# Attention and expert layer on one core: norms in token order, a second weighing in three passes, and a reordered front

## The chip, the cores and the metric

One core of a Trainium2 chip runs the whole program in one launch. The metric is the device time of that launch in microseconds (us).

## The reference

Everything is float32: attention with 16 query heads on 4 key heads over 1024 tokens, then a layer of 2 shared and 32 routed experts.

```python
# T=1024, D=256, H=16, KVH=4, HD=128, G=4, CAP=50
q = rmsnorm((x @ wq.T) per head, q_gamma); k = rmsnorm((x @ wk.T) per head, k_gamma); v = x @ wv.T
attn = CAP * tanh((q @ k.T) * HD**-0.5 / CAP), causal, softmax over keys
x = layernorm(x + concat(attn @ v) @ wo.T)
# 2 shared experts (mean) + 32 routed, hidden 176, relu, softmax router, top 6 renormalised
x = layernorm(x + shared(x) + sum_e gate_e * expert_e(x))
```

## The kernel before

The program is written out per engine: each engine has its own instruction list, in order, and the lists are joined by semaphores (`signal`). What an engine does next is therefore fixed by hand; an instruction that waits holds all behind it on that engine.

**Two ways to multiply.** A product of float32 operands goes either as one f32 matmul (two records in the trace) or split (`split3`): each operand is stored as a rounded part `hi` (a copy by ScalarE, type fp32r) and the rest `lo` (a subtraction by VectorE, helper `lo`, L733), and three fp32r passes hi*hi, lo*hi, hi*lo add up in PSUM. All matmuls of attention go through `accumulate` (L1150).

**Heads.** Attention runs over 16 heads, 5 steps each (`HEAD_STEPS`). Step n: `score` (three passes), `tanh` and `exp` on ScalarE, `mask` on VectorE, then `weigh`, the product of the values with the probabilities into `o_ps`. Steps 0, 1, 3, 4 have 1024 columns, step 2 has 512. Only steps in `PARTED` are weighed in three passes, and none of the last head (`is_parted`); that needs `prob_hi_part` on ScalarE (right after `exp(n + 1)`) and `prob_lo_part` on VectorE. The loop over n on TensorE is score(n+3), early(n), weigh(n), late(n); `early` and `late` carry the projection of q two heads ahead, transposes and the output projection. VectorE also adds the probabilities up (`add`, L812 and L823), and in some heads splits weights or keys; the heads 1, 5 and 9 split the next group's wq.

**Norms.** A unit is one head of k (j = -4 to -1) or q (j = 0 to 15). `leave_unit` on ScalarE takes it out of PSUM twice, as Square (L484) and as a copy scaled by gamma (L488). TensorE transposes the squares (`turn_squares`, L1190), VectorE sums them (`square_sum`, L739) into `q_sum`, `variance` (L746) follows, POOL takes the power -0.5 (L448) into `q_rinv`, 128 x 8, one column for each tile of 128 tokens. It has to come back as one value for each token on every partition. In the front TensorE does this (`spread`, L1208, into PSUM). In the heads SP writes `q_rinv` to DRAM (L384), waits, and reads it broadcast to all partitions into `rinv_all` (L388), 1024 values in the order (partition, tile); `normalise` (L762) reads them 8 elements apart.

**Front.** Before head 0 come six units, `FRONT` = -4, 0, 1, -3, -2, -1, and v in four parts (`project_v`), as f32 matmuls on raw weights and xT. Two PSUM slots (`score_ps`) take them in turn, so each must be emptied by ScalarE (`leave_front`, `v_copy`) before the next but one. Two pairs of buffers hold squares and raw values, by t % 2. x is split late in the front (`x_hi_part`, `x_lo_part`), wq too; both are first needed for unit 2 in head 0. The first DMAs are wkv[0] (512 KB, all of k's weights), x in two halves of 512 KB, gammas, wq, wkv[1] (v), wo, res.

Of the kernel before, what the change touches and what calls it, by code (L numbers as in the profile page):

```python
# [53 lines left out]
PARTED = (3,)  # L54
# [12 lines left out]
UNITS = FRONT + tuple(range(2, H))  # L67

# [81 lines left out]
def layer(nc, dram):  # L150
    with ExitStack() as ctx:
# [35 lines left out]

        xT = prob_sum[:].rearrange("p a b c -> p a (b c)")

        def square_of(t):  # L190

            return prob[:, 1, :] if t < len(FRONT) and t % 2 else q_square[:]

        def raw_of(t):
            return prob[:, 2, :] if t < len(FRONT) and t % 2 else q_raw[:]

        def before(t):

            return t - 2 if t < len(FRONT) else t - 1
# [23 lines left out]
        wkv_in = [signal(f"w{n}_in", unit=16) for n in "kv"]  # L223
# [126 lines left out]
        def _(sp):  # L350
            sp.dma_start(wkv[0], dram["wkv"][0]).then_inc(wkv_in[0].sem, 16)
# [5 lines left out]
            sp.dma_start(wkv[1], dram["wkv"][1]).then_inc(wkv_in[1].sem, 16)  # L357
            sp.dma_start(wo_raw[:], dram["wo"][0]).then_inc(wo_in.sem, 16)
# [12 lines left out]
            for j in range(2, H):  # L371
# [12 lines left out]
                sp.dma_start(dram["rinv"][u % 2], q_rinv[:]).then_inc(rinv_out.sem, 16)  # L384
# [3 lines left out]
                sp.dma_start(rinv_all[:], dram["rinv"][u % 2].rearrange("p i -> (p i)").partition_broadcast(P)  # L388
# [85 lines left out]
        def _(act):  # L474
            act.wait_ge(gammas_in.sem, gammas_in.at(0))

            def leave_unit(j, b, src):
# [48 lines left out]

            def wo_hi_part(g):
# [13 lines left out]
            def exp(n):  # L541
# [48 lines left out]

            leave_front(-4, 0)
            leave_front(0, 1)
            leave_front(1, 2)
# [5 lines left out]
            v_copy(1, 4)  # L599
            for b in range(NB):  # L600
# [980 lines left out]
```

## Time and profile before

| | us |
|---|---|
| median of 3 runs | 695.91 (692.61 to 697.28) |
| profiled execution, its time | 693.76 |
| its span, first to last instruction | 691.8 |
| TensorE busy | 663.6 (96%) |
| VectorE busy | 510.5 (74%) |
| ScalarE busy | 374.1 (54%) |
| POOL busy | 61.3 (9%) |

The span goes from the first to the last instruction; the time has a little around it. The busy time is an average over stages: the front ends at about 65 us, the heads go on to about 395 us, the experts follow. A group of matmuls can show a longer busy time than it adds, since records overlap; the distance from one start to the next tells what a product costs.

### The profile page before, as it was taken

How to read it: one execution, taken by the hardware profiler on the slowest of the kernel's cores; microseconds unless marked ns; L12 is line 12 of the kernel's file. 1: busy time of each engine (PE TensorE's matmuls, PEld its weight loads, DVE VectorE, ACT ScalarE, POOL GpSimd, SP SyncE). 2: the span in 40 equal slices, each digit the busy share in tenths (PEclk: the TensorE clock that was granted, in tenths of full speed). 3: DMA queues.
4: the chain of work that ended last, by engine and by line, in shares of the span. 5: the costliest groups of instructions: out<-in, count | busy, mean ns of one | idle time of the engine just before them, and what ended most of it. 6: DMA issues, size and time to landing. Idle time of an engine off the chain costs nothing.

```text
span 691.8 us, 9769 instructions
## 1 busy us (share of the span) xinstructions
PE 663.6 (96%) x3182; PEld 520.1 (75%) x3182; DVE 510.5 (74%) x1009; ACT 374.1 (54%) x467; POOL 61.3 (9%) x44
## 2 busy tenths in 40 slices
PE   5997999999999999999999979999999999999994
PEld 2546787787877888777887767888888888888873
DVE  0536599999898998989989848666666666666665
ACT  2465877767777677776666434434333333334332
POOL 0301111011110111101110114000000000000001
PEclk9999999999999999999999989999999999999998
DMA  6001100011010100011020000211111111111101
GB/s 243 0 1 32 61 31 32 32 61 32 32 32 30 62 32 32 0 31 32 32 64 3 9 1 23 62 53 53 45 45 45 45 45 48 55 48 45 45 23 62
DMA packets 22547, 28.77 MB, mean 42 GB/s; under 512 B 4720, under 2 KB 18928, under 8 KB 22512
## 3 DMA queue, kind: packets, MB, share of 16 engines
q1 hardware_dynamic: 22512, 28.32, 13.0%
q8 instruction: 19, 0.31, 0.2%
q14 instruction: 16, 0.13, 0.1%
HBM read 27.21 MB, written 1.11 MB: 41 GB/s over the span
## 4 chain that ended last, share of the span: by engine, by line
PE 92%; DVE 4%; issue 1%; DMA 1%; POOL 1%; ACT 1%; ACTq 0%; SPq 0%; DVEq 0%
PE psum_attn L1150 68%; PE psum_attn L1447 18%; PE psum_attn L1190 4%; DMA prob_sum<-in_xT 1%; POOL q_rinv L448 1%; PE psum_attn L1208 1%; PE psum_attn L1474 0%; DVE q_sum L739 0%; DVE prob_sum L1137 0%; DVE stats L984 0%; DVE x_lo L1032 0%; ACT v_all L655 0%; DVE q_square L1089 0%; DVE v_all L1085 0%; PE psum_attn L1520 0%
## 5 line engine op out<-in xcount | busy, mean ns | idle before, releaser
L689 ACT ACTIVATE capped<-psum_attn,b 128x1024 f32<-128x1024 f32 x44 | 49.1, 1115 | 145.0 <-PE psum_attn L1150 145.0
L1021 DVE TENSOR_TENSOR qT_lo<-prob,qT_hi 128x1024 fp32r<-128x1024 f32 x44 | 53.9, 1225 | 78.1 <-ACT qT_hi L700 78.1
L1150 PE MATMUL psum_attn<-prob,v_all 128*128 128x512 f32 (+3 forms) x324 | 108.9, 467 | 0.0
L1150 PE MATMUL psum_attn<-x_hi,wq_hi 128*128 128x512 f32 x244 | 100.9, 413 | 4.6 <-DVE x_lo L1032 4.6
L538 ACT ACTIVATE capped<-psum_attn 128x1024 f32<-128x1024 f32 (+1 forms) x80 | 75.2, 940 | 55.4 <-PE psum_attn L1150 55.2
L1150 PE MATMUL psum_attn<-x_lo,wq_hi 128*128 128x512 f32 x244 | 96.1, 394 | 0.0
L1150 PE MATMUL psum_attn<-x_hi,wq_lo 128*128 128x512 f32 x244 | 95.8, 392 | 0.0
L558 ACT ACTIVATE prob<-capped 128x1024 f32<-128x1024 f32 (+1 forms) x80 | 77.4, 968 | 13.8 <-DVE capped L796 13.8
L1447 PE MATMUL psum_attn<-qT_hi,wq_hi 128*128 128x512 f32 x188 | 74.3, 395 | 0.6 <-DVE qT_lo L1021 0.6
L1447 PE MATMUL psum_attn<-qT_lo,wq_hi 128*128 128x512 f32 x188 | 74.3, 395 | 0.0
L1447 PE MATMUL psum_attn<-qT_hi,wq_lo 128*128 128x512 f32 x188 | 74.0, 394 | 0.0
L1150 PE MATMUL psum_attn<-qT_hi,kT_hi 128*128 128x512 f32 x192 | 73.3, 382 | 0.1
L448 POOL TENSOR_TENSOR q_rinv<-q_var,minus_half 128x8 f32<-128x8 f32 x20 | 45.8, 2289 | 308.4 <-DVE q_var L746 308.4
L1150 PEld LDWEIGHTS psum_attn<-prob,v_all 128*128 128x128 f32 x324 | 52.9, 190 | 25.8 <-issue 23.5
L1150 PE MATMUL psum_attn<-qT_lo,kT_hi 128*128 128x512 f32 x192 | 66.5, 346 | 0.0
L1150 PE MATMUL psum_attn<-qT_hi,kT_lo 128*128 128x512 f32 x192 | 66.4, 346 | 0.0
L812 DVE TENSOR_TENSOR prob_sum<-prob_sum,prob 128x128 f32<-128x128 f32 (+3 forms) x125 | 63.7, 509 | 2.7
L1150 PEld LDWEIGHTS psum_attn<-x_hi,wq_hi 128*128 128x128 f32 x244 | 46.2, 189 | 17.9 <-DVE x_lo L1032 5.1
L853 DVE SCALAR_TENSOR_TENSOR res<-psum_attn,inv_sum,res 128x256 f32<-128x256 f32 x128 | 54.5, 476 | 6.7 <-PE psum_attn L1150 6.6
L1150 PEld LDWEIGHTS psum_attn<-x_hi,wq_lo 128*128 128x128 f32 x244 | 46.3, 190 | 11.3
L1150 PEld LDWEIGHTS psum_attn<-x_lo,wq_hi 128*128 128x128 f32 x244 | 46.1, 189 | 10.1
L1015 DVE TENSOR_TENSOR prob<-capped 128x1024 f32<-128x1024 f32 x43 | 52.4, 1218 | 0.0
(145 smaller groups left out, 1160.4 us busy)
## 6 DMA issues: line engine op xcount, KB each, us to landing
wq_raw<-in_w SPq DMA_DIRECT2D x95, 128.0 KB, 2.1
rinv_all<-rinv SPq DMA_DIRECT2D x14, 512.0 KB, 3.6
wq_raw<-in_wq SPq DMA_DIRECT2D x4, 512.0 KB, 3.4
wo_raw<-in_wo SPq DMA_DIRECT2D x4, 512.0 KB, 3.3
capped<-in_wkv SPq DMA_DIRECT2D x2, 512.0 KB, 5.9
prob_sum<-in_xT SPq DMA_DIRECT2D x2, 512.0 KB, 7.3
res<-in_x SPq DMA_DIRECT2D x1, 1024.0 KB, 10.5
out_x<-v_all SPq DMA_DIRECT2D x2, 512.0 KB, 3.3
```

The lines of the kernel that those rows point to most:

```text
L448: nc.gpsimd.tensor_tensor(q_rinv[:], q_var[:], minus_half[:], ALU.pow).then_inc(q_rinv_done.sem, 1)
L538: nc.scalar.activation(capped[:, n % 3, 0:w], score_ps[n % 2][:, 0:w], ACT.Tanh, scale=SCALE / CAP).then_inc(tanh_done.sem, 1)
L558: nc.scalar.activation(prob[:, n % 3, 0:w], capped[:, n % 3, 0:w], ACT.Exp, scale=CAP).then_inc(exp_done.sem, 1)
L689: nc.scalar.activation(hidden[:, s, :], slot[s], ACT.Relu, bias=bias).then_inc(relu_done.sem, 1)
L812: op = nc.vector.tensor_tensor(to, to, one, ALU.add)
L853: last = nc.vector.scalar_tensor_tensor(out=res[:, i, :], in0=bank[:, k * D:(k + 1) * D], scalar=inv_sum[:, h % 2, i:i + 1], in1=res[:, i, ...
L1015: nc.vector.tensor_tensor(gated[:, s, :], hidden[:, s, :], gatesT[:], ALU.mult).then_inc(gate_done.sem, 1)
L1021: nc.vector.tensor_tensor(h_lo[:, s, :], gated[:, s, :], f32(h_hi[:, s, :]), ALU.subtract).then_inc(h_split.sem, 1)
L1150: mm = nc.tensor.matmul(out, stationary, moving, start=first and j == 0, stop=final and j == len(passes) - 1, skip_group_check=True)
L1190: mm = nc.tensor.transpose(out[:, i * P:(i + 1) * P], rows[:, i * P:(i + 1) * P], ident[:])
L1208: mm = nc.tensor.transpose(rinv_of(t, b)[:, i * P:(i + 1) * P], q_rinv[:, b * HALF + i:b * HALF + i + 1].broadcast_to([P, P]), ident[:])
L1447: mm = nc.tensor.matmul(yT[d][b], stationary, moving, start=step == 0 and j == 0, stop=False, skip_group_check=True)
```

## The change

- `PARTED` goes from (3,) to (1, 3): step 1 too is weighed in three passes.
- The DRAM buffer of the norms is (2, NB, P, HALF) instead of (2, P, NT). The Square in the heads is stored so that tile i holds the tokens 4c + i; so the transposed sums, written as rows of 4 values for each half, lie in token order, and `normalise` reads and writes contiguously. The Square writes with 128 elements between neighbours. The write to DRAM has pieces of 4 values instead of 8.
- In the front v, the k units -3, -2, -1 and q unit 1 go in three passes; units -4 and 0 stay f32. For that wkv is split (into `oT_hi`, `oT_lo`, `prob_hi`, `prob_lo`), x and wq are split at its beginning, and three pairs of buffers replace two, with the waits that follow.
- The first DMA brings only the weights of unit -4 (128 KB); the rest of wkv[0] comes after wkv[1].
- The orders of the front on TensorE, ScalarE and VectorE change.

```diff
-PARTED = (3,)
+PARTED = (1, 3)
+FRONT_PAIR = (0, 1, 2, 1, 2, 0)
+FRONT_BEFORE = (None, None, None, 1, 2, 0)
...
+        wkv_hi = [w.rearrange("p (c k) -> p c k", c=DC) for w in (oT_hi[:, 0, :], prob_hi[:])]
+        wkv_lo = [w.rearrange("p (c k) -> p c k", c=DC) for w in (oT_lo[:, 0, :], prob_lo[:])]
+        squares = q_square[:], prob[:, 1, :], prob[:, 0, :]
+        raws = q_raw[:], prob[:, 2, :], capped[:, 2, :]
...
-            return rinv_all[:].rearrange("p (c i) -> p i c", i=NT)[:, b * HALF:(b + 1) * HALF, :]
+            return rinv_all[:, b * QB:(b + 1) * QB]
...
@@ sync
-            sp.dma_start(wkv[0], dram["wkv"][0]).then_inc(wkv_in[0].sem, 16)
+            sp.dma_start(wkv[0][:, :, 0:HD], dram["wkv"][0][:, :, 0:HD]).then_inc(wk0_in.sem, 16)
...
             sp.dma_start(wkv[1], dram["wkv"][1]).then_inc(wkv_in[1].sem, 16)
+            sp.dma_start(wkv[0][:, :, HD:], dram["wkv"][0][:, :, HD:]).then_inc(wkv_in[0].sem, 16)
...
-                sp.dma_start(dram["rinv"][u % 2], q_rinv[:]).then_inc(rinv_out.sem, 16)
+                sp.dma_start(dram["rinv"][u % 2].rearrange("b p i -> p b i"),
+                             q_rinv[:].rearrange("p (b i) -> p b i", b=NB)).then_inc(rinv_out.sem, 16)
...
-                sp.dma_start(rinv_all[:], dram["rinv"][u % 2].rearrange("p i -> (p i)").partition_broadcast(P)
+                sp.dma_start(rinv_all[:], dram["rinv"][u % 2].rearrange("b p i -> (b p i)").partition_broadcast(P)
@@ scalar
-                if t >= 2:
+                if before(t) is not None:
                     act.wait_ge(q_turned.sem, q_turned.at(NB * before(t) + b))
-                nc.scalar.activation(square_of(t)[:, cols], src, ACT.Square).then_inc(q_squared.sem, 1)
-                if t >= 2:
+                square, whole = square_of(t)[:, cols], src
+                if t >= len(FRONT):
+                    square = square.rearrange("p (i c) -> p c i", i=HALF)
+                    whole = src.rearrange("p (c i) -> p c i", i=HALF)
+                nc.scalar.activation(square, whole, ACT.Square).then_inc(q_squared.sem, 1)
+                if before(t) is not None:
                     act.wait_ge(q_normed.sem, q_normed.at(NB * before(t) + b))
...
+            def wkv_hi_part(n):
+                act.wait_ge(wkv_in[n].sem, wkv_in[n].at(0))
+                first = 0 if n else HD
+                nc.scalar.activation(wkv_hi[n][:, :, first:], wkv[n][:, :, first:], ACT.Copy).then_inc(wkv_hi_done.sem, 1)
...
+                if n == 2:
+                    act.wait_ge(q_normed.sem, q_normed.at(NB * 4 + 1))
...
-                if n == 1:
-                    act.wait_ge(q_turned.sem, q_turned.at(NB * (len(FRONT) - 1) + 1))
+                if n < 2:
+                    act.wait_ge(q_turned.sem, q_turned.at(NB * (4 - n) + 1))
                 if n == 2:
-                    act.wait_ge(q_normed.sem, q_normed.at(NB * (len(FRONT) - 1) + 1))
+                    act.wait_ge(q_normed.sem, q_normed.at(NB * 3 + 1))
...
+            for b in range(NB):
+                x_hi_part(b)
+            act.wait_ge(gammas_in.sem, gammas_in.at(0))
             leave_front(-4, 0)
+            wq_hi_part(0)
             leave_front(0, 1)
+            wkv_hi_part(1)
             leave_front(1, 2)
...
             v_copy(1, 4)
+            wkv_hi_part(0)
+            v_copy(2, 5)
             for b in range(NB):
                 q_hi(1, b)
-            x_hi_part(0)
-            v_copy(2, 5)
-            x_hi_part(1)
             v_copy(3, 6)
...
-            wq_hi_part(0)
             tanh(0)
@@ vector
-                raw = raw_of(t)[:, cols]
-                if t >= len(FRONT):
-                    raw, to = (x.rearrange("p (i c) -> p i c", i=HALF) for x in (raw, to))
-                nc.vector.tensor_tensor(to, raw, rinv_of(t, b), ALU.mult).then_inc(q_normed.sem, 1)
+                nc.vector.tensor_tensor(to, raw_of(t)[:, cols], rinv_of(t, b), ALU.mult).then_inc(q_normed.sem, 1)
...
+            def wkv_lo_part(n):
+                dve.wait_ge(wkv_hi_done.sem, wkv_hi_done.at(1 - n))
+                first = 0 if n else HD
+                lo(wkv_lo[n][:, :, first:], wkv[n][:, :, first:], wkv_hi[n][:, :, first:]).then_inc(wkv_split.sem, 1)
...
+            for b in range(NB):
+                x_lo_part(b)
+            wq_lo_part(0)
+            wkv_lo_part(1)
             front_variance(0)
+            front_variance(1)
             norm_both(-4)
-            front_variance(1)
-            for b in range(NB):
-                k_lo(0, b)
             norm_both(0)
             front_variance(2)
             for b in range(NB):
+                k_lo(0, b)
+            for b in range(NB):
                 q_lo(0, b)
+            wkv_lo_part(0)
             norm_both(1)
             for b in range(NB):
                 q_lo(1, b)
             v_lo_part(0)
-            for b in range(NB):
-                x_lo_part(b)
             front_variance(3)
-            norm_both(-3)
             front_variance(4)
             dve.wait_ge(mask_made.sem, mask_made.at(0))
             mask(0)
+            norm_both(-3)
+            front_variance(5)
             norm_both(-2)
-            wq_lo_part(0)
-            front_variance(5)
...
@@ tensor
             def project(j, b, out):
...
+                if j in (-KVH, 0):
...
+                    whole = wq_raw if j == 0 else wkv[0]
+                    passes = [(whole[:, c, w], xT[:, c, cols]) for c in range(DC)]
+                else:
+                    if j < 0:
+                        pe.wait_ge(wkv_split.sem, wkv_split.at(1))
+                    else:
+                        pe.wait_ge(wq_split.sem, wq_split.at(j // G))
                     pe.wait_ge(x_split.sem, x_split.at(b))
-                if j < 2:
-                    passes = [(w[:, c, :], xT[:, c, cols]) for c in range(DC)]
-                else:
-                    passes = [x for c in range(DC) for x in split3(wq_hi[:, c, w], wq_lo[:, c, w],
+                    passes = [x for c in range(DC) for x in split3(parts[0][:, c, w], parts[1][:, c, w],
                                                                    x_hi[:, c, cols], x_lo[:, c, cols])]
...
-                pe.wait_ge(wkv_in[1].sem, wkv_in[1].at(0))
+                pe.wait_ge(wkv_split.sem, wkv_split.at(0))
+                pe.wait_ge(x_split.sem, x_split.at(1))
...
-                                    [(xT[:, c, tok], wkv[1][:, c, :]) for c in range(DC)])
+                        x for c in range(DC) for x in split3(x_hi[:, c, tok], x_lo[:, c, tok],
+                                                             wkv_hi[1][:, c, :], wkv_lo[1][:, c, :])])
```

TensorE's order in the front afterwards (`front_spread(t)` is spread of both halves, `free(t)` a wait until ScalarE has copied unit t out):

```
project_front(-4, 0); project_front(0, 1); front_squares(0); free(0)
project_front(1, 2); front_squares(1); free(1)
project_v(0, 3); front_spread(0); free(2); project_v(1, 4); front_spread(1); front_squares(2)
v_copied(0); project_v(2, 5); v_copied(1); project_v(3, 6); front_spread(2)
v_copied(2); project_front(-3, 7); v_copied(3); project_front(-2, 8); front_squares(3); free(3)
project_front(-1, 9); front_squares(4); free(4); score(0); front_spread(3)
front_squares(5); free(5); score(1); front_spread(4); score(2); front_spread(5)
```

Before, each front_spread stood directly behind the next projection or score, and score(2) behind spread(5).

## Rows read from the trace of the kernel before

**Rows 1.** Page, part 1: busy us (share of the span), instructions.
```profile
PE 663.6 (96%) x3182; PEld 520.1 (75%) x3182; DVE 510.5 (74%) x1009; ACT 374.1 (54%) x467; POOL 61.3 (9%) x44
```

**Rows 2.** Busy time by stretch: length, PE, PEld, DVE, ACT, POOL, clock, DMA.
```profile
42.00:64.10 22.10, 17.55 (x83) 11.17 (x82) 11.49 (x19) 11.52 (x18) 4.91 (x3) 1.00 0.08 24
...
159.88:181.31 21.43, 21.43 (x116) 17.18 (x115) 19.29 (x39) 15.70 (x22) 2.54 (x1) 1.00 0.08 26
181.31:202.84 21.53, 21.53 (x115) 17.09 (x115) 20.23 (x40) 15.49 (x21) 2.54 (x1) 1.00 0.15 50
```

**Rows 3.** Timeline of TensorE in one head: start, busy, what.
```profile
163.40 0.39 PE L1150 MATMUL psum_attn<-prob_hi,v_hi 128*128 128x512 f32 x1
...
164.79 0.28 PE L1150 MATMUL psum_attn<-wo_hi,oT_hi 128*128 128x256 f32 x1
...
176.99 1.88 PE L1150 MATMUL psum_attn<-prob,v_all 128*128 128x512 f32 x4
178.71 0.60 PE L1190 MATMUL psum_attn<-ident,prob_sum 128*128 128x128 f32 x4
```

**Rows 4.** Timeline of VectorE in the same head.
```profile
160.73 1.22 DVE L733 TENSOR_TENSOR prob_lo<-prob,prob_hi 128x1024 fp32r<-128x1024 f32 x1
...
169.27 2.28 DVE L762 TENSOR_TENSOR q_norm<-q_raw,rinv_all 128x512 f32<-128x512 f32 x2
...
174.85 0.68 DVE L823 TENSOR_TENSOR prob_sum<-prob 128x512 f32<-128x512 f32 x1
...
177.19 0.69 DVE L739 TENSOR_REDUCE q_sum<-psum_attn 128x4 f32<-128x512 f32 x1 [0.45 <-PE psum_attn L1190]
```

**Rows 5.** Timeline of ScalarE in the same head.
```profile
169.30 0.60 ACT L579 ACTIVATE oT_hi<-psum_attn 128x512 fp32r<-128x512 f32 x1 [1.33 <-PE psum_attn L1150]
...
172.09 0.60 ACT L484 ACTIVATE q_square<-psum_attn 128x512 f32<-128x512 f32 x1 [0.37 <-PE psum_attn L1150]
...
175.20 0.60 ACT L484 ACTIVATE q_square<-psum_attn 128x512 f32<-128x512 f32 x1 [0.48 <-PE psum_attn L1150]
...
176.75 1.02 ACT L538 ACTIVATE capped<-psum_attn 128x1024 f32<-128x1024 f32 x1 [0.38 <-PE psum_attn L1150]
...
179.28 1.06 ACT L567 ACTIVATE prob_hi<-prob 128x1024 fp32r<-128x1024 f32 x1
```

**Rows 6.** Timeline of POOL and SP in the same head, and the DMA view's landing time.
```profile
160.90 2.54 POOL L448 TENSOR_TENSOR q_rinv<-q_var,minus_half 128x8 f32<-128x8 f32 x1 [18.89 <-DVE q_var L746]
...
165.07 0.32 SPq L388 DMA_DIRECT2D rinv_all<-rinv  x1
...
rinv_all<-rinv SPq DMA_DIRECT2D x14, 512.0 KB, 3.6
```

**Rows 7.** Groups of VectorE by line and shape: busy us, mean ns, idle before.
```profile
L762 DVE TENSOR_TENSOR q_norm<-q_raw,rinv_all 128x512 f32<-128x512 f32 x28 | 31.4, 1162 | 2.7 <-DMA rinv_all<-rinv 2.7
...
L762 DVE TENSOR_TENSOR q_norm<-q_raw,psum_attn 128x512 f32<-128x512 f32 x2 | 1.3, 684 | 1.6 <-PE psum_attn L1208 1.6
```

**Rows 8.** The chain that ended last, its pieces in the front: start, us.
```profile
1.20 6.99 DMA prob_sum<-in_xT
...
34.19 13.73 PE psum_attn L1150 x32
```

**Rows 9.** Timeline of the front: TensorE's start and last holes, and POOL.
```profile
8.33 6.54 PE L1150 MATMUL psum_attn<-prob_sum,capped 128*128 128x512 f32 x8 [8.33 <-DMA prob_sum<-in_xT]
...
14.71 3.60 PE L1150 MATMUL psum_attn<-prob_sum,wq_raw 128*128 128x512 f32 x8
...
57.17 1.09 PE L1208 MATMUL psum_attn<-ident,q_rinv 128*128 128x128 f32 x8 [1.63 <-POOL q_rinv L448]
...
61.76 1.64 POOL L448 TENSOR_TENSOR q_rinv<-q_var,minus_half 128x8 f32<-128x8 f32 x1 [4.64 <-DVE q_var L746]
63.45 1.09 PE L1208 MATMUL psum_attn<-ident,q_rinv 128*128 128x128 f32 x8 [2.92 <-POOL q_rinv L448]
...
65.09 0.39 PE L1150 MATMUL psum_attn<-qT_hi,kT_hi 128*128 128x512 f32 x1
```

More of the change, by code:

```diff
@@ L185, in layer @@
         wkv = [capped[:, n, :].rearrange("p (c k) -> p c k", c=DC) for n in range(2)]
+        wkv_hi = [w.rearrange("p (c k) -> p c k", c=DC) for w in (oT_hi[:, 0, :], prob_hi[:])]
+        wkv_lo = [w.rearrange("p (c k) -> p c k", c=DC) for w in (oT_lo[:, 0, :], prob_lo[:])]
         xT = prob_sum[:].rearrange("p a b c -> p a (b c)")
+        squares = q_square[:], prob[:, 1, :], prob[:, 0, :]
+        raws = q_raw[:], prob[:, 2, :], capped[:, 2, :]
         def square_of(t):
-            return prob[:, 1, :] if t < len(FRONT) and t % 2 else q_square[:]
+            return squares[FRONT_PAIR[t] if t < len(FRONT) else 0]
         def raw_of(t):
-            return prob[:, 2, :] if t < len(FRONT) and t % 2 else q_raw[:]
+            return raws[FRONT_PAIR[t] if t < len(FRONT) else 0]
         def before(t):
-            return t - 2 if t < len(FRONT) else t - 1
+            return FRONT_BEFORE[t] if t < len(FRONT) else t - 1
         psum = ctx.enter_context(nc.psum_tensor("psum_attn", [P, 8, 512], F32))
@@ L1349, in late, with front_spread, free @@
                     project_out(h - 1, 1, 1, late_ps)
+            def front_spread(t):
+                for b in range(NB):
+                    spread(t, b)
+            def free(t):
+                pe.wait_ge(q_copied.sem, q_copied.at(NB * t + 1))
             project_front(-4, 0)
@@ L1353, in _ @@
             front_squares(0)
-            pe.wait_ge(q_copied.sem, q_copied.at(NB * 0 + 1))
+            free(0)
             project_front(1, 2)
-            for b in range(NB):
-                spread(0, b)
             front_squares(1)
-            pe.wait_ge(q_copied.sem, q_copied.at(NB * 1 + 1))
+            free(1)
             project_v(0, 3)
-            for b in range(NB):
-                spread(1, b)
+            front_spread(0)
+            free(2)
+            project_v(1, 4)
+            front_spread(1)
             front_squares(2)
-            pe.wait_ge(q_copied.sem, q_copied.at(NB * 2 + 1))
-            project_v(1, 4)
-            for b in range(NB):
-                spread(2, b)
             pe.wait_ge(v_copied.sem, v_copied.at(0))
@@ L1371, in _ @@
             project_v(3, 6)
+            front_spread(2)
             pe.wait_ge(v_copied.sem, v_copied.at(2))
@@ L1376, in _ @@
             front_squares(3)
-            pe.wait_ge(q_copied.sem, q_copied.at(NB * 3 + 1))
+            free(3)
             project_front(-1, 9)
-            for b in range(NB):
-                spread(3, b)
             front_squares(4)
-            pe.wait_ge(q_copied.sem, q_copied.at(NB * 4 + 1))
+            free(4)
             score(0)
-            for b in range(NB):
-                spread(4, b)
+            front_spread(3)
             front_squares(5)
-            pe.wait_ge(q_copied.sem, q_copied.at(NB * 5 + 1))
+            free(5)
             score(1)
-            for b in range(NB):
-                spread(5, b)
+            front_spread(4)
             score(2)
+            front_spread(5)
             for n in range(STEPS):
@@ L1575 @@
         dram[name] = nc.dram_tensor(f"in_{name}", a.shape, F32, kind="ExternalInput").ap()
[L1576 removed]
+    dram["rinv"] = nc.dram_tensor("rinv", (2, NB, P, HALF), F32, kind="Internal").ap()
     dram["out"] = nc.dram_tensor("out_x", (T, D), F32, kind="ExternalOutput").ap()
```

25 lines of the change are left out of this document (11 added, 14 removed).

## The prediction

> **What bounds the kernel now.** I read the page's first part, then the busy times by stretch, then TensorE's timeline in one head, then what VectorE and ScalarE do beside it, and last the front. TensorE is busy 663.6 us of the span, 96% [rows 1]. The stretches say where the rest lies [rows 2]. From 42.00 to 64.10 TensorE works 17.55 of 22.10 us, so 4.55 are holes; in a head of the steady part (159.88 to 181.31, 21.43 us) it works all 21.43. So a head gets shorter only by TensorE having less to do, provided that nobody else fills up. VectorE is the next: 19.29 us in that head, and 20.23 of 21.53 in the one after it, which also splits weights of wq. ScalarE has 15.70 and 15.49. Two things decide the case: matrix work in the heads, with VectorE watched; and in the front both matrix work and holes.
>
> **Heads: two of five weighings split.** Step 1 is two products of 512 columns. In one f32 pass they take from 176.99 to 178.71, 1.72 us [rows 3]. Step 3, of the same size, is already in three passes: 163.40 to 164.79, 1.39 us [rows 3]. Saving 0.33 us a head. `is_parted` leaves out the last head, so 15 x 0.33 = 5.0 us, if TensorE stays the bound.
>
> What the split needs beside it: one conversion on ScalarE, 1.06 us [rows 5], and one subtraction on VectorE, 1.22 us [rows 4], both of 1024 elements as for step 3. ScalarE's falls behind exp(1), where ScalarE now sits idle for 1.33 us until 169.30 [rows 5]; cost nothing. The buffer's old reader is step 3 of the head before, done at 164.79. VectorE's subtraction stands behind add(0), ahead of add(1) at 174.85 [rows 4]. Put there, it runs from about 174.85 to 176.1 and the weighing wants it at 176.99: 0.9 us to spare even before the next item. Behind it in VectorE's queue are add(1), the q and k subtractions and the sum of squares at 177.19, which begins after an idle 0.45 [rows 4].
>
> **Heads: norms in token order.** `normalise` takes 1162 ns with the interleaved norms of `rinv_all`, and 684 ns with contiguous ones in the front [rows 7]. The new layout makes every operand contiguous; I take 684 (the low bound of the gain is nothing, if the stride isn't the reason). That is 2 x 0.48 = 0.96 us less a head, ahead of prob_lo(1), so the subtraction would run from 173.9 to 175.1. VectorE's sum per head: 19.29 + 1.22 - 0.96 = 19.55 against a head of 21.10; in the heads that split wq 20.49 of about 21.2. Tight there: 0.7 us of idle in all is left to catch up in, where now 1.3 is. I take no loss, and as its bound 0.3 us (half of the 0.6 that goes) in each of the three such heads, 0.9.
>
> The price of the layout is paid at the Square on ScalarE, whose output now goes out 128 elements apart. No row has a strided write by ScalarE. Below it costs nothing (about 0.60 us as in [rows 5]); above, by the nearest row, VectorE's strided read (1162 against 684, 1.7 times), about 1.0. I take 1.0, being nearest to that row. Two of them add 0.8 us a head; idle gaps of 0.37, 0.48 and 0.38 us stand at the two Squares and the tanh after them [rows 5], and exp(2) and tanh(4) which follow are wanted by TensorE microseconds later. ScalarE comes to 15.70 + 1.06 + 0.8 = 17.6 of 21.10. Cost nothing. The Trainium skill (SBUF — State Buffer, section "Door 1: The DMA port swizzle") says that SBUF has lines of 16 bytes and that every access crossing to a new line pays; by it the read of `rinv_all`, 32 bytes apart, had to be slow, with which the two normalise rows agree, and the Square's write, 512 bytes apart, must pay too, which no run here shows yet. By that rule the sum stays what it is unless the penalty is much larger than on the read; that case is a rival below.
>
> The round trip through DRAM: POOL ends the power at 163.44, the broadcast is issued at 165.07 and lands 3.6 us later, 168.7 [rows 6]; VectorE takes it at 169.27 [rows 4]: 0.6 to spare. Twice the pieces, of 16 bytes, in a 4 KB write: between nothing and a doubling of the 1.6 us. I take 0.1. Doubled, VectorE would start 1.0 late, of which the shorter normalise gives back 0.96. Nothing.
>
> Heads: -5.0 us (bounds -5.0 and about -1).
>
> **Front: what it removes.** In the front an f32 product of 512 columns is two records; 32 of them take 13.73 us [rows 8], 0.86 us a product. In three passes it is 1.39 / 2 = 0.70 us [rows 3]. Sixteen products of v and four each of q unit 1 and three k units, 32 in all, change: 32 x 0.165 = 5.3 us of matrix time less. Units -4 and 0 stay f32.
>
> **Front: the start.** TensorE waits for x until 8.33 [rows 9]; the chain has the transfer of x for 6.99 us from 1.20 [rows 8]. In that time 1024 KB, wkv[0] and the first half of x, had to land, 146 KB/us. 384 KB less ahead of x is 2.6 us at this rate, 1.2 if x was kept back by all that flows beside it. I take 1.8: start at 6.5. The first eight records then take 6.38 us (8.33 to 14.71), the next eight under 3.6 [rows 9], twice the pace, as the engine's levels of 1.2 and 2.4 GHz would give, though the granted clock shows no change. I let the slow stretch be as long as before, so the start gains 1.8 and no more.
>
> **Front: the holes.** I followed the new orders by hand, each 1024-element conversion 1.05 on ScalarE and 1.22 on VectorE, a pair of sums and variance 1.5, a power 1.65 [rows 9], a pair of normalises 1.3, eight transposes 0.87, two Squares with their copies 2.2. TensorE starts at 6.5, ends units -4 and 0 and the first squares at about 17.2, unit 1 at 20.0. Then it waits for the sums of unit -4: VectorE has wkv_lo of v in front of them, which waits for wkv_hi, behind both `leave_front` on ScalarE; TensorE goes on at about 20.7. A hole of 0.7 to 0.9 that was not there. v in parts, the spreads of units -4 and 0 and the squares of unit 1 are done at about 29.9: POOL's powers and the k weights lie behind this. v 2 and 3, spread(2), units -3, -2, -1 with their squares: score(0) at about 46.3. The tightest cover is v_copy(3), which stands behind q_hi(1) on ScalarE, done at 38.9 for a unit that wants its bank at 39.0. The end is a chain as now: tanh(0), mask, norm(-3), sums(5) on VectorE, POOL, spread(5). Now the holes there are 1.63 and 2.92 us [rows 9]; after, score(1) and score(2) stand inside the wait, and I get one hole of 1.9. A power beside a busy VectorE takes up to 2.54 [rows 6] instead of 1.64 [rows 9], so I add 0.4. Holes: 0.9 + 1.9 + 0.4 = 3.2 against some 5 now: -1.9. The three raw pairs and the conversions of x and wq ahead of everything cause no other wait, as these run beside the slow stretch.
>
> Front: -5.3 - 1.8 - 1.9 = -9.0 us. Step 3's scores, at 65.09 now [rows 9], begin at about 56. Bounds: -5 (no gain at the start, holes back) to -12.1 (with the slow stretch's whole 3.1 us saved).
>
> **Sum.** -5.0 - 9.0 = -14.0 us. The profiled execution has a span of 691.8 and took 693.76 us; so 677.8 and 679.8 for one like it. The three runs' median is 695.91, and with the profiled one their mean is near 695. I take a before of 695.3, between that and the median: 681.3 us.
>
> **Rivals.**
> VectorE becomes the bound in the heads: if the stride is not what made normalise slow, it has 20.5 us a head and 21.45 in the three that split wq, more than 21.10. For it: VectorE works 20.23 us in such a head already [rows 2]. Against: two contiguous operands in SBUF cost 0.68 at the other subtractions [rows 4, 7]. Then the heads give 1 instead of 5: 685.3. Chance 0.12.
> The front's conversions hold TensorE: k weights or v copies come late, or x comes no sooner. For it: ScalarE has four conversions more ahead of unit 1's copies (two of x, wq, wkv of v); against: they are 1.05 each and run while TensorE is slow. Gain of the front 5: 685.5. Chance 0.13.
> The slow stretch is shorter, as TensorE starts elsewhere in it: up to 3.1 more: 678.5. Chance 0.08.
> The other side: the Squares' scattered write. ScalarE has 15.70 + 1.06 = 16.8 us a head; two Squares of d instead of 0.6 fill 21.1 at d = 2.8. The front's 9 us are spent when 14 heads take 22.07, at d = 3.25; from there on the kernel is slower. At d = 3.5 a head is 22.56, and the time 695.3 - 9 + 14 x 1.13 = 702. It would show as TensorE waiting for tanh and prob. Against: no strided row is above 1.7 times. [...] Chance 0.03.
>
> **Numbers.** The forecast has 0.64. About 1% (7 us, to 689) is what a measurement of this kernel can tell from no change, its runs lying 4.7 us apart. The forecast, the third rival and most of the first two are beyond: faster 0.92, same 0.05, slower 0.03. The range takes 676 (most of the third rival, with the run-to-run spread) to 687 (the first two).
>
> **What would show it.** A head of 21.10 us with TensorE without holes, step 1's six passes in 1.39; normalise near 684 ns; the Square's duration (0.6 to 1.0); VectorE 19.5 a head; first product at 6.5; step 3's scores at 56; span 678. Wrong if a head stays at 21.4 (VectorE or ScalarE bound), if x lands at 8 again, or if holes above 4 us stand between 15 and 56.

## The result and the profile after

The changed kernel takes 684.12 us, median of 6 runs (679.79 to 686.57), beside 694.87 (692.61 to 697.28) for the kernel before in 6 runs: ratio 0.9845, 95% interval 0.9811 to 0.9878. The forecast was 681.3 us, range 676 to 687, and faster. The profiled execution took 685.38 us, its span is 683.6 (before 693.76 and 691.8): 8.2 us less where 14.0 were forecast.

Part 1 of the page of the changed kernel (`after`), which answers to [rows 1]:

```profile
PE 656.8 (96%) x3244; PEld 534.5 (78%) x3244; DVE 514.8 (75%) x1026; ACT 401.8 (59%) x484; POOL 61.1 (9%) x44
```

TensorE is still busy 96%, so this line cannot say where six microseconds stayed. Landmarks in TensorE's timeline can: P, the first product; U, the start of the second unit, eight records later; S, the first product of head 0's step 3, which forecast and [rows 9] follow; A, the first product of the last head's output projection, close to the end of attention; E, the end of the span. For the two profiled executions, in us:

| | P | U | S | A | E |
|---|---|---|---|---|---|
| before | 8.33 | 14.71 | 65.09 | 392.71 | 691.8 |
| after | 7.01 | 12.65 | 54.85 | 381.83 | 683.6 |

| stretch | before | after | measured | forecast |
|---|---|---|---|---|
| start, to U | 14.71 | 12.65 | -2.06 | -1.8 |
| front, U to S | 50.38 | 42.20 | -8.18 | -7.2 |
| heads, S to A | 327.62 | 326.98 | -0.64 | -5.0 |
| behind attention, A to E | 299.1 | 301.8 | +2.7 | 0 |

So the start and the front gave a little more than they should, the heads almost nothing, and the experts, which the change does not touch, took longer in this execution. The start came out near its sum by two misses that cancel: the first product came 1.3 us earlier where 1.8 were forecast, and the slow first eight records, taken as 6.38 us as before, took 5.64 (7.01 to 12.65). Two questions: where the 5 us of the heads are, and what the 2.7 are.

**The front after.** Timeline of TensorE, the rows that answer to [rows 9], with the first new hole:

```profile
7.01 5.80 PE L1182 MATMUL psum_attn<-prob_sum,capped 128*128 128x512 f32 x8 [7.01 <-DMA prob_sum<-in_xT]
12.65 3.60 PE L1182 MATMUL psum_attn<-prob_sum,wq_raw 128*128 128x512 f32 x8
...
20.33 1.25 PE L1228 MATMUL psum_attn<-ident,prob 128*128 128x128 f32 x8 [0.44 <-DVE q_sum L767]
...
54.01 1.09 PE L1246 MATMUL psum_attn<-ident,q_rinv 128*128 128x128 f32 x8 [1.44 <-POOL q_rinv L462]
54.85 0.48 PE L1182 MATMUL psum_attn<-qT_hi,kT_hi 128*128 128x512 f32 x1
```

The hole before the squares' transposes that the working foresaw is there, 0.44 us, and two holes for POOL's powers have become one, 1.44. The last row is step 3's first score, at 54.85, forecast for 56.

**An inner head after.** Busy time by stretch in two successive heads (columns as in [rows 2]); the second also splits wq:

```profile
149.22:170.32 21.10, 21.10 (x117) 17.55 (x117) 19.33 (x40) 17.37 (x23) 2.54 (x1) 1.00 0.09 26
170.32:191.52 21.20, 21.20 (x117) 17.47 (x117) 20.21 (x41) 17.35 (x22) 2.54 (x1) 1.00 0.20 51
```

21.10 us a head, to the hundredth what was forecast, TensorE without a hole, VectorE 19.3 to 20.2 of it. The head that splits wq went from 21.53 [rows 2] to 21.20, the same 0.33. Ten inner heads, from the group at 107.02 to that at 318.22, take 211.20 us; before they took 214.49 (117.03 to 331.52): 3.29 less, ten times 0.33. So in the inner heads nothing is lost. Behind the gain stand these groups by line and shape (as [rows 7]), VectorE's and ScalarE's:

```profile
L787 DVE TENSOR_TENSOR q_norm<-q_raw,rinv_all 128x512 f32<-128x512 f32 x28 | 18.0, 685 | 6.0 <-DMA rinv_all<-rinv 6.0
...
L501 ACT ACTIVATE q_square<-psum_attn 128x512 f32<-128x512 f32 x32 | 33.2, 1038 | 15.1 <-PE psum_attn L1182 15.1
```

Normalise fell from 1162 ns to 685. The 1038 ns of the Square is a mean over 32, and four of these lie in the front, still contiguous, at 0.60 us. The 27 scattered ones between 60 and 340 us take 29.74 us, 1.10 each, where it was 594 ns before: 1.8 times. ScalarE hides it. The Trainium skill's rule in SBUF — State Buffer (section "Door 1: The DMA port swizzle") is that an access pays for each line of 16 bytes it crosses to. The trace agrees with it for the write too now, 1.8 times here, beside 1.7 times for the read.

**Where the heads lost.** That leaves the heads at both ends. The holes of TensorE between 60 us and the end of attention are two:

```profile
81.51 0.50 PE L1182 MATMUL psum_attn<-prob_hi,v_hi 128*128 128x512 f32 x1 [0.64 <-DVE prob_lo L761]
...
355.13 0.50 PE L1182 MATMUL psum_attn<-prob_hi,v_hi 128*128 128x512 f32 x1 [1.75 <-DVE prob_lo L761]
```

The first is step 1 of head 1, the second step 1 of head 14, the last that is split. Both wait for exactly the subtraction that the change adds. (A group is a run of matmuls in the chain that ended last; the same one is taken in every head.) From S to the group at 107.02 the changed kernel takes 52.17 us, before 51.94 (65.09 to 117.03), though three split weighings lie in it (heads 0 to 2) that should save 0.99: 1.2 lost. Not all of it is the split's: without the split this stretch takes 52.18 us (e1) and 52.33 (e3), 0.2 to 0.4 more than before, for a reason that stays open. From the group at 318.22 to A it takes 63.61, before 61.19, where two (heads 13 and 14) should make it 60.53: 3.1 lost. Together with the inner heads, 3.29 - 0.23 - 2.42 = 0.64, the row of the table.

What VectorE does before the second hole, its timeline in head 14:

```profile
349.26 1.29 DVE L787 TENSOR_TENSOR q_norm<-q_raw,rinv_all 128x512 f32<-128x512 f32 x2 [0.47 <-DMA rinv_all<-rinv]
350.47 1.60 DVE L842 TENSOR_TENSOR prob_sum<-prob_sum,prob 128x512 f32<-128x512 f32 x3
352.00 0.68 DVE L860 TENSOR_TENSOR oT_lo<-psum_attn,oT_hi 128x512 fp32r<-128x512 f32 x1
352.60 0.41 DVE L826 TENSOR_TENSOR capped<-capped,causal 128x256 f32<-128x256 f32 x1
...
353.86 1.22 DVE L761 TENSOR_TENSOR prob_lo<-prob,prob_hi 128x1024 fp32r<-128x1024 f32 x1
```

The weighing could run at 353.4. VectorE waits 0.47 us for the norms, then normalises, then adds, subtracts and masks for 3.4 us, and only then makes `prob_lo`, to 355.08. In head 14 the projection two heads ahead no longer exists: TensorE's list is shorter and it comes to step 1 earlier, while VectorE has its whole list. The queue order that leaves room in an inner head leaves none here.

The trace of the kernel before shows this already. In head 14 its weighing of step 1 and VectorE's step-1 addition, the place where the subtraction was to be put, begin at:

```profile
366.84 1.92 PE L1150 MATMUL psum_attn<-prob,v_all 128*128 128x512 f32 x4
...
367.83 0.68 DVE L823 TENSOR_TENSOR prob_sum<-prob 128x512 f32<-128x512 f32 x1
```

The addition stands 1.0 us behind the weighing; in the inner head of [rows 3] and [rows 4] it stands 2.1 us ahead of it (174.85 and 176.99). With 1.22 us more for the subtraction and 0.96 less for normalise, an estimate from these rows is a subtraction that ends 1.25 us too late; the 0.47 us of waiting for the norms come on top, and 1.75 was measured.

Head 1 is another case, since its list on TensorE is a full one. There VectorE stands idle for the norms of unit 2, the first that come through DRAM:

```profile
75.65 1.29 DVE L787 TENSOR_TENSOR q_norm<-q_raw,rinv_all 128x512 f32<-128x512 f32 x2 [3.45 <-DMA rinv_all<-rinv]
```

Before, it was idle for 2.73 us at this place, which is all of the 2.7 in [rows 7]; then its queue follows without a gap up to `prob_lo`, which ends at 81.46.

The hole of head 14 is 1.75 us, not 3.1. The rest is the clock, by busy time by stretch behind it:

```profile
356.00:357.00 1.00, 1.00 (x4) 0.70 (x3) 1.00 (x3) 0.10 (x1) 0.00 (x0) 0.53 0.03 8
357.00:358.00 1.00, 1.00 (x6) 0.90 (x5) 0.96 (x4) 0.60 (x1) 0.00 (x0) 0.50 0.00 0
358.00:359.00 1.00, 1.00 (x4) 0.81 (x4) 0.97 (x3) 0.46 (x1) 0.00 (x0) 0.50 0.00 0
359.00:360.00 1.00, 1.00 (x7) 0.90 (x6) 1.00 (x2) 0.00 (x0) 0.00 (x0) 0.77 0.00 0
```

TensorE stood still, ran again from 355.13, and from 356 to over 359 has 0.50 of its clock, the level of 1.2 GHz. The rows of 355 to 356 and 360 to 361 have 1.00. Full speed less the granted share, added up over the four rows between, is 0.47 + 0.50 + 0.50 + 0.23 = 1.7 us. Hole and clock come to 3.45, a little more than the 3.1. A profile of e6 (below), whose heads are the same program, has the hole, 1.72 us, and the clock at 1.00 behind it:

```profile
357.53 0.50 PE L1182 MATMUL psum_attn<-prob_hi,v_hi 128*128 128x512 f32 x1 [1.72 <-DVE prob_lo L761]
```

From the same group to A it takes 61.98 us (320.65 to 382.63) where `after` takes 63.61. So of the 3.1 us the clock is 1.6 and the hole 1.5.

**Behind attention.** The same column, the granted clock, is 0.68 and 0.67 in the two stretches 390 to 400 and 400 to 410 us of this execution, 0.99 and 0.67 before. By the same sum 6.5 us are lost against 3.4, which is about the 2.7. Whether the change does that, a second profile of the same kernel must say (below).

### The profile page after: what moved, and what is told of

It is laid out like the page before. It is cut to its first block, busy times and chain, and to the rows that moved or that the text cites. A ratio compares the mean times of both kernels' runs of the same rounds, so it can differ in the third digit from the quotient of the medians.

```text
span 683.6 us, 9946 instructions
## 1 busy us (share of the span) xinstructions
PE 656.8 (96%) x3244; PEld 534.5 (78%) x3244; DVE 514.8 (75%) x1026; ACT 401.8 (59%) x484; POOL 61.1 (9%) x44
## 4 chain that ended last, share of the span: by engine, by line
PE 87%; DVE 6%; DMA 3%; ACT 1%; issue 1%; POOL 1%; SPq 0%; ACTq 0%; DVEq 0%
PE psum_attn L1182 63%; PE psum_attn L1487 18%; PE psum_attn L1228 4%; DMA rinv_all<-rinv 1%; POOL q_rinv L462 1%; DMA prob_sum<-in_xT 1%; PE psum_attn L1514 1%; PE psum_attn L1246 1%; DVE prob_lo L761 1%; DVE prob_sum L842 1%; DVE q_sum L767 0%; DMA rinv<-q_rinv 0%; DVE prob_sum L1169 0%; DVE stats L1016 0%; DVE x_lo L1064 0%
## 5 line engine op out<-in xcount | busy, mean ns | idle before, releaser
L1182 PE MATMUL psum_attn<-x_hi,wq_hi 128*128 128x512 f32 x248 | 103.8, 419 | 5.0 <-DVE x_lo L1064 4.9
L1182 PE MATMUL psum_attn<-x_lo,wq_hi 128*128 128x512 f32 x248 | 99.0, 399 | 0.0
L1182 PE MATMUL psum_attn<-x_hi,wq_lo 128*128 128x512 f32 x248 | 98.8, 398 | 0.0
L1182 PE MATMUL psum_attn<-prob,v_all 128*128 128x512 f32 (+3 forms) x264 | 80.7, 438 | 0.0
L1182 PEld LDWEIGHTS psum_attn<-x_hi,wq_hi 128*128 128x128 f32 x248 | 47.6, 192 | 18.5 <-DVE x_lo L1064 5.3
L1182 PEld LDWEIGHTS psum_attn<-prob,v_all 128*128 128x128 f32 x264 | 42.7, 190 | 18.5 <-issue 16.3
L1182 PEld LDWEIGHTS psum_attn<-x_hi,wq_lo 128*128 128x128 f32 x248 | 47.8, 193 | 11.6
L1182 PEld LDWEIGHTS psum_attn<-x_lo,wq_hi 128*128 128x128 f32 x248 | 47.7, 192 | 10.6
```

What stands on the lines that cost most here:

```text
L1182: mm = nc.tensor.matmul(out, stationary, moving, start=first and j == 0, stop=final and j == len(passes) - 1, skip_group_check=True)
```

## The experiments

Theory: the front gives all of the gain, and step 1's split gives nothing net since VectorE's subtraction is late in heads 1 and 14. Rivals: the layout (Square, the DMA's small pieces) costs what the split gains; or the split is worth its 5 us and what is missing is the clock. S to A is the measure for the heads, as it holds neither the start nor the experts. Two profiles of the changed kernel have 326.98 and 327.40 (`after` and e8), so 0.4 us can't be told from none; and of all profiles only these two have the clock's fall, 1.6 us, inside this stretch. Each ratio is to the kernel before on the same chip (7 runs each time; medians 693.33 for e1 to e4, 694.05 for e5 to e8, 694.29 for e9 and e10).

**e1: without the split of step 1.**

```diff
-PARTED = (1, 3)
+PARTED = (3,)
```

> The changed kernel with step 1 weighed in one f32 pass again. Theory (the split gives 0.33 us in each of 15 heads and costs two holes at the same step of heads 0 and 14, some 0.9 and 1.75 us, the second with a stretch at the lower clock behind it): a head is 21.43 us, no hole before the weighing of step 1 in either head, and the span is only 0.5 to 2 us above the changed kernel's 683.6. Rival (the split is worth its full 5 us and the missing time is elsewhere): the span is 5 us above, 688.6.

684.62 us, ratio 0.9869 [0.9814, 0.9923]; S to A 327.42 against 326.98 and 327.40 with the split. As the change has it, and with the clock's fall, the split of fifteen weighings brings nothing that can be told from none; where the clock stays up (e6, 325.47) it brings 2.0 us. The rival of 5 us falls. The span, forecast at 0.5 to 2 us above 683.6, is 680.3, as U came 0.9 us earlier (11.72) and A to E took 299.0 us instead of 301.8, neither of which the edit touches. This expectation and e4's speak of a hole in head 0; it is in head 1.

**e2: the old layout of the norms, with the split.** `normalise` reads 8 elements apart again, the Square writes contiguously, the DRAM buffer is (2, P, NT).

```diff
-            return rinv_all[:, b * QB:(b + 1) * QB]
+            return rinv_all[:].rearrange("p (c i) -> p i c", i=NT)[:, b * HALF:(b + 1) * HALF, :]
```

> The changed kernel with the norms in their old layout (Square contiguous, 8-value pieces to DRAM, normalise reading 8 elements apart). Theory (VectorE has room for 1.22 us more a head): heads stay at 21.10 to 21.2, in the three that split wq up to 21.5; VectorE works 20.3 us a head; the hole in head 14 grows by about 1 us, as two normalises of 1.16 stand ahead of prob_lo. Span +1 to +2.5. Rival (VectorE is the bound without the shorter normalise): heads of 21.4 and more, span +4 and more.

685.96 us, ratio 0.9884 [0.9828, 0.994]; S to A 328.02. The group of normalise, and all engines from 100 to 300 us, of e2 and then of the changed kernel:

```profile
L785 DVE TENSOR_TENSOR q_norm<-q_raw,rinv_all 128x512 f32<-128x512 f32 x28 | 31.7, 1177 | 2.5 <-DMA rinv_all<-rinv 2.5
...
100.00:300.00 200.00, 199.88 (x1094) 164.77 (x1093) 192.99 (x382) 156.26 (x202) 23.23 (x10) 1.00 0.10 33
```

```profile
100.00:300.00 200.00, 200.00 (x1103) 166.51 (x1102) 186.48 (x384) 164.09 (x203) 24.69 (x10) 1.00 0.11 33
```

VectorE is busy 193.0 of 200 us, and TensorE, which shows no holes, takes 21.31 us a head on average (106.58 to 340.99 is eleven heads), not the 21.1 to 21.2 that was expected: 0.19 of the split's 0.33 are gone. The matrix records overlap; what shows the loss is the waits of the weight loads, between 106 and 300 us four for VectorE's `prob_lo` (0.9 us) and three for `key_sum` (1.2 us). The hole in head 14 is 2.10 us, not 1 us longer as expected, and the span 681.4, not 1 to 2.5 above 683.6; the clock stays at 1.00 behind this hole. So the layout costs nothing net, it is what lets the split pay in inner heads.

**e3: both undone, the front alone.** The edits of e1 and e2 together.

> The kernel before with the new front alone (step 1 in one pass, norms in the old layout). Theory: the front gives 10.2 us as in the changed kernel, and nothing of it is lost later: step 3's scores of head 0 begin at 54.9, heads take 21.43, span 691.8 - 10.2 = 681.6, below the changed kernel's profiled 683.6. Rival (the end of attention is timed by something else, and the front's gain is partly given back there): span 684 or more.

683.64 us in 6 runs, ratio 0.9841 [0.9789, 0.9892], the same as the whole change's 0.9845. S to A is about 328.0, U to S 42.18. The four of its six executions with the clock at 0.991 or 0.992 have spans of 681.4 to 681.9, where 681.6 was forecast; the profiled one has 685.7 at 0.987. The gain of the change, as measured, is the gain of its front.

**e4: the subtraction first.** `prob_lo(n + 1)` stands at the beginning of step 0 in VectorE's list, ahead of the normalises, instead of behind `add(n)`. It waits for `prob_hi(n + 1)` alone, which is made early; nothing else is changed.

```diff
                 if i == 0:
+                    if n + 1 < STEPS and is_parted(n + 1):
+                        prob_lo_part(n + 1)
                     if 2 <= h + 1 < H:
                         normalise(h + 1, 0)
                         normalise(h + 1, 1)
...
                     add(n)
-                    if n + 1 < STEPS and is_parted(n + 1):
-                        prob_lo_part(n + 1)
```

> The changed kernel with prob_lo of step 1 put ahead of the two normalises, the additions and the mask in VectorE's order. Theory (both holes come from VectorE reaching prob_lo late, behind the normalises that wait for the norms' DMA): the holes in heads 0 and 14 go, step 1's weighing of head 14 follows its scores at once, the clock stays full there, span 683.6 - 0.9 - 1.75 - 1.5 = about 679.5. Rival (the wait moves to mask, exp or q's split behind it): the hole is back elsewhere in the same head, span within 1 us of 683.6.

680.15 us, ratio 0.9802 [0.9743, 0.9861]; S to A 323.81, that is 3.2 us less than the changed kernel in `after`, and 1.7 less than the same program in e6, where the clock did not fall. VectorE's timeline in head 14, and the one hole that TensorE has left there:

```profile
347.41 1.21 DVE L761 TENSOR_TENSOR prob_lo<-prob,prob_hi 128x1024 fp32r<-128x1024 f32 x1
348.54 1.28 DVE L787 TENSOR_TENSOR q_norm<-q_raw,rinv_all 128x512 f32<-128x512 f32 x2
...
354.56 0.47 PE L1182 MATMUL psum_attn<-qT_hi,kT_hi 128*128 128x512 f32 x1 [0.41 <-DVE qT_lo L761]
```

The subtraction now ends at 348.62 for a weighing that begins at 352.10, and its own 1.2 us lie partly where VectorE waited for the norms: all waits for `rinv_all` come to 0.9 us, in the changed kernel to 6.0. From 355 to 360 us the clock is 1.00. The hole of head 1 is gone too. This is the cause, shown from the other side: VectorE reaches the subtraction too late.

**e5: sums first in the front.** e4, and in the front the sums of unit -4 stand ahead of the subtraction that splits v's weights.

```diff
-            wkv_lo_part(1)
             front_variance(0)
+            wkv_lo_part(1)
             front_variance(1)
```

> prob_lo of step 1 first in its step, and in the front VectorE's sums of unit -4 ahead of the subtraction of v's weights. Theory (TensorE's early hole of about 0.5 us comes from that order; the front's end follows its matrix work): the second squares start at once behind unit 1, step 3's scores of head 0 begin 0.5 to 0.7 us earlier relative to the first product, span 676.7 against 677.3 with the lo-first order alone. Rival (v's weights are then late by the same amount, or the front ends by the chain tanh, mask, sums, power): the scores begin at the same distance, no gain.

679.34 us, ratio 0.9804 [0.9758, 0.9849]. The hole at 20.33 is gone; U to S is 41.36, 0.84 less than with it (0.5 to 0.7 were expected): the 0.44 in brackets is what the profile calls idle, the distance shows the whole price. S to A stays at 323.78.

**e6: all of k's weights first.** The changed kernel, but the remaining 384 KB of `wkv[0]` are sent right behind the first 128 KB, ahead of x.

```diff
             sp.dma_start(wkv[0][:, :, 0:HD], dram["wkv"][0][:, :, 0:HD]).then_inc(wk0_in.sem, 16)
+            sp.dma_start(wkv[0][:, :, HD:], dram["wkv"][0][:, :, HD:]).then_inc(wkv_in[0].sem, 16)
```

> The changed kernel with the rest of the k weights (384 KB) sent directly behind the first 128 KB, ahead of x, so that x comes behind the same bytes as before the change. Theory (the small first transfer is what lets x land early): the first product starts 1.3 to 1.9 us later, at about 8.3 instead of 7.0 or 6.5, and step 3's scores of head 0 by the same. Rival (x is kept back by everything in flight, not by what is ahead of it): starts at 7.0 to 7.3.

685.03 us, ratio 0.9867 [0.9809, 0.9924]. TensorE's first row:

```profile
8.58 6.57 PE L1182 MATMUL psum_attn<-prob_sum,capped 128*128 128x512 f32 x8 [8.58 <-DMA prob_sum<-in_xT]
```

P is 8.58 where the changed kernel has 7.01 and, profiled again, 6.98: the small first DMA is worth 1.6 us at the first product, 2.5 against the earliest (the other kernels with it start at 6.08 to 7.08). U to S, 42.17, doesn't care. S to A is 325.47, 1.5 and 1.9 us less than in the two other profiles of these heads: the hole of head 14 is there, the fall of the clock is not. With a step of 1.6 us against an interval of 8 us, the ratio alone would not have shown it.

**e7: the order of e4 with the norms of e2.**

> Old layout of the norms, but prob_lo of step 1 first in its step. Theory (the split needs VectorE to reach prob_lo in time, and the order alone does that in most heads; what stays is VectorE's sum, 20.5 us a head, 21.45 where wq is split): heads 21.1 to 21.2, those with wq 21.5, eleven heads in about 233 us against 234.4 with the order as changed; span 678 to 680. Rival (only the shorter normalise makes room, whatever the order): eleven heads again in 234.4 us.

683.84 us, ratio 0.9847 [0.9806, 0.9888]; S to A 326.92, 3.1 more than e4. Between 126.67 and 339.84 ten heads take 213.17, so 21.32 each, as in e2, with VectorE busy 192.1 of 200 us; between 106 and 300 us the loads of weights now wait 2.6 us for `key_sum`. The span is 682.4, where 678 to 680 were expected. So it came out as the rival had it: the order alone does not rescue the inner heads. S to A in the profiles without the clock's fall in head 14, in us, one profile each (two of the same kernel lay 0.4 apart):

| | norms old | norms new |
|---|---|---|
| no split of step 1 | 327.99 (e3) | 327.42 (e1) |
| split, order of the change | 328.02 (e2) | 325.47 (e6) |
| split, subtraction first | 326.92 (e7) | 323.81 (e4) |

With the old norms the split brings nothing, or 1.1 us with the new order; with the new norms it brings 2.0, and with the new order too 3.6. The fall of the clock takes 1.5 to 1.9 of the 2.0 away again.

**e8: the changed kernel again.**

> The changed kernel itself once more, on the same chip as the three others. Theory: front, heads of 21.10 us and the hole of about 1.75 us in head 14 come out the same; what moves between executions is the granted clock after attention, so the span is 678 to 680 where the mean clock is 0.990 or more and 683 to 685 where it is 0.985 or less. Rival (the low clock belongs to this kernel and its hole): the clock is low in most of its executions, 0.985 or less, and falls right behind the hole.

683.03 us, ratio 0.9851 [0.9814, 0.9888]; profiled span 680.9 where `after` had 683.6. P, U, S and A agree within 0.3 us (6.98, 12.35, 54.56, 381.96), the hole of head 14 is 1.89 and the clock falls behind it, 0.66 from 355 to 360 as in `after`. The difference is behind A: 298.9 instead of 301.8. Granted clock from 390 to 400 and from 400 to 410: 0.68 and 1.00, where `after` has 0.68 and 0.67. So the +2.7 in the table is not the change's: the same kernel has it or has it not. The fall behind the hole came in both these profiles and not in e6's.

**e9: no split in the end heads.** The changed kernel, its order as it is; step 1 stays in one f32 pass in heads 0 and 14.

```diff
-    return n % NSTEP in PARTED and n < STEPS - NSTEP
+    return n % NSTEP in PARTED and n < STEPS - NSTEP and n not in (1, NSTEP * (H - 2) + 1)
```

> The changed kernel, its orders untouched, with step 1 of heads 0 and 14 in one f32 pass again (13 heads split instead of 15). From step 3's scores of head 0 to the last head's output projection the kernel before takes 327.6 us and the changed one 327.0 to 327.4. Theory (the split is worth 0.33 us in each inner head and is lost in these two alone): 327.6 - 13 x 0.33 = 323.3, at most 324; no hole at step 1 of head 14; span about 677.5 to 679.5. Rival (VectorE is late for step 1 in the end heads because of the whole change, and the hole goes to the next wait): 326 or more.

681.59 us, ratio 0.9798 [0.9751, 0.9845]; S to A 324.07, where at most 324 was expected. By leaving two of fifteen weighings alone the kernel gains 2.9 us in S to A against `after`, 1.4 against e6. Head 0 has no hole, so its part in this edit tests nothing; the edit was meant for both holes and reaches only that of head 14. 13 x 0.33 = 4.3 off 327.62 is 323.3, and the hole of head 1, whose step 1 is still split, makes most of the rest:

```profile
82.41 0.50 PE L1181 MATMUL psum_attn<-prob_hi,v_hi 128*128 128x512 f32 x1 [0.60 <-DVE prob_lo L760]
```

So the loss in head 14 belongs to the split there, not to a slow end of attention whatever is done.

**e10: a version on top.** e5, with `q_lo(h + 1, 0)` ahead of `add(n)` in step 1, for the 0.41 us that e4 has left.

> prob_lo first, the sums first in the front, and q's subtraction ahead of step 1's addition. Theory (the hole of 0.41 us that is left in head 14 waits for q's subtraction behind that addition): this hole goes too, the stretch from step 3's scores of head 0 to the last output projection is 323.4 instead of 323.8 us. Rival (it waits for ScalarE's conversion of q, not for VectorE's order): 323.8 as before.

677.69 us (677.04 to 680.69), ratio 0.9766 [0.9722, 0.981]; S to A 323.59. Its hole in head 14:

```profile
356.48 0.38 PE L1182 MATMUL psum_attn<-wo_hi,oT_hi 128*128 128x256 f32 x1 [0.53 <-DVE key_sum L866]
```

The 0.41 before the scores went, 0.53 came before the output projection: VectorE is now what counts in head 14, and the order only chooses who waits; 0.2 us are left of it. This is the best version, ahead of the kernel before by 2.3% (1.9 to 2.8) and of the changed one (0.9851 in e8) by about 0.9%. By the landmarks e4's move is 1.7 us of the difference to the changed kernel, 3.2 with the clock that falls in head 14, e5's is 0.84 and e10's own 0.2. The rest of the 0.9% lies behind attention, where A to E is 297.9 us here and 298.9 and 301.8 in the two profiles of the changed kernel, and may be chance.

## Why the prediction came out as it did

**Right.** The direction, and its ground: TensorE bounds the kernel, and less matrix work shortens it. The front: -10.2 us with the start, for -9.0. Most of its sizes held: first product 7.01 for 6.5; 32 products in three passes; the early hole, 0.44, together with what it costs 0.84, for 0.7 to 0.9. The holes at the end were put too high: 2.3 forecast (1.9 and 0.4 for a slower power), 1.44 measured, which is most of the 1.2 us that start and front gave beyond the sum. In the start luck helped: 0.5 us too much was claimed for x, and the slow stretch, let "as long as before", gave 0.7 back. An inner head, 21.10 us; normalise 685 ns for 684; the scattered Square 1.10 us for "about 1.0"; ScalarE's additional work without effect. Neither large rival came in the form in which it was written: VectorE is not the bound of an inner head (e2 and e7 show that without the shorter normalise it would have been, at 21.3 us a head), and the front's conversions held nothing but the early hole.

**The step that failed.** "Put there, it runs from about 174.85 to 176.1 and the weighing wants it at 176.99: 0.9 us to spare", multiplied by fifteen. The cover was read in one inner head and carried to all. It holds there: in head 2 of the changed kernel the subtraction ends at 102.14 and the weighing begins at 102.97. In head 1, where the norms land late, TensorE waits 0.64 us, in head 14 1.75, and there the clock adds 1.6. The heads gave 0.6 us and not 5.0, and 2.2 where the clock did not fall (e6); e4 and e9 give back 3.2 and 2.9, or 1.7 and 1.4 without the clock's part. The bound taken for this, 0.9 us in the three heads that split wq, was looked for in the wrong heads: those gain their 0.33 like the others (21.53 to 21.20). That the clock could fall behind a hole in the heads stands in no term of the sum.

**A smaller one.** The round trip through DRAM: "Twice the pieces ... I take 0.1. Doubled ... Nothing." From the issue of the write to that of the broadcast SP takes 1.56 to 3.25 us in the changed kernel's fourteen units, in the old layout 1.40 nearly always (1.60 and 1.78 once each in the kernel before); the broadcast then lands after 3.7 to 4.1 us, by the median of each run, instead of 3.5 or 3.6. The long writes fell in inner heads, where, as the working had it, nothing came of them. In head 1 the landing, 4.13 us, is in the chain of waits that leads to the hole; but e2 has that hole too, 0.6 us, with the quicker landing and the longer normalise, and no run tried the transfer by itself.

**The total.** In medians the kernels lie 10.75 us apart where the sum was 14.0. The heads lack 4.4, the start and front have 1.2 too much; that gives 10.8. These terms are from two profiled executions that lie 8.2 us apart, and executions of the changed kernel differ by 6.8 us, so the close agreement is chance. Two times of the rivals are a little off their own terms: front 5 and heads 5 give 685.3, not 685.5, and 3.1 us more gives 678.2, not 678.5. The range held the time, as it reached to cases in which the heads give 1 us; the likeliest case, with 5, did not come. That 684.1 lies in it is partly luck.

**Open.** Why the clock falls behind a hole of 1.75 and 1.89 us and not behind one of 2.10 (e2) and 1.72 (e6). What makes the broadcast of an unchanged size land later. Whether the clock behind attention is better in e5 and e10 (0.83 and 1.00 in the two stretches of 10 us, A to E 297.9 in both) for a reason that they share, or by chance; e4 has 0.83 and 1.00 there too but 0.66 from 385 to 390 before, and A to E 299.3; e9, without the hole in head 14 too, has 0.66 twice.

## What to carry to other kernels

A conversion that feeds the busiest engine has to be checked in the first and last iterations of the loop as well as in an inner one: in head 14, where TensorE's work ahead runs out, it arrives sooner and the helper does not, and in head 1 the helper itself starts late, as its first data are late. The trace before the change had signs of both, the addition 1.0 us behind the weighing in head 14 and the 2.73 us of waiting in head 1. Put the result that this engine waits for ahead of work that nobody awaits; here one moved line brought 1.7 us, 3.2 with the clock, where the whole second split had brought 2.0, and nothing with the clock. And price an edit together with what it needs: with the old norms the split brought nothing, with the new ones 2.0 us, with the new order too 3.6.

## What the runs showed of the hardware

A hole in TensorE's work can cost twice. Behind 1.75 us (`after`) and 1.89 us (e8) the granted clock fell to 0.50, the level of 1.2 GHz, for some 3 us, at a price of 1.6 to 1.8 us (63.61 and 63.75 us from the group in head 12 to A, 61.98 in e6); behind 2.10 us (e2) and 1.72 us (e6) it stayed at 1.00. Busy time by stretch, the row of 355 to 360 us of e2, where `after` and e8 have a clock of 0.66:

```profile
355.00:360.00 5.00, 2.90 (x17) 2.41 (x16) 4.93 (x12) 4.07 (x5) 0.00 (x0) 1.00 0.01 2
```

The same program differs by up to 3 us between executions behind attention, where TensorE waits 3.3 and 2.5 us for `x_lo`: 301.8 and 298.9 us from A to E. The slow stretch at the very start, eight records, took from 4.90 us (e4) to 6.41 us (e6); the prediction had taken it as fixed at 6.38. And with 4 KB written to DRAM in 16-byte pieces, 1.56 to 3.25 us passed from the issue of the write to that of the read behind it; with 32-byte pieces it was 1.40 in nearly all units, at most 1.78.
